# Stage 1 written out without its loop, and the first sweep of stage 2 joined to the warm blocks

**Trace summary.** How to read it: one execution, slowest core, us unless ns; L and a number is a source line. 1 busy time by engine, 2 the same in 40 slices (tenths; PEclk the granted TensorE clock), 3 DMA queues, 4 the chain that set the end, 5 groups by cost and what they waited for, 6 DMA issues and landing times. The chain is left out here.

```text
span 7109.3 us, 116781 instructions
## 1 busy us (share of the span) xinstructions
PE 6409.4 (90%) x33294; PEld 4564.9 (64%) x33294; DVE 6336.0 (89%) x14185; ACT 5796.9 (82%) x11641; POOL 3193.4 (45%) x1925
## 2 busy tenths in 40 slices
PE   7999899898989989899898998988999689999998
PEld 5666566565655556566555665656566478888887
DVE  7999999999999999999999999999999756666664
ACT  8999899898989989899898998989999555555554
POOL 4555555555555555555555555555555300000000
PEclk9999999999999999999999999999999899999999
DMA  6888788787878878788788887878888668888887
GB/s 139 170 174 173 166 174 174 161 177 165 179 169 173 174 170 172 165 174 173 167 173 171 178 172 163 173 167 171 173 173 172 137 157 202 202 202 202 202 201 157
DMA packets 1067109, 1232.39 MB, mean 173 GB/s; under 512 B 86608, under 2 KB 902736, under 8 KB 1033808
## 3 DMA queue, kind: packets, MB, share of 16 engines
q0 software_dynamic: 165888, 671.16, 50.1%
q1 hardware_dynamic: 900688, 554.81, 29.7%
HBM read 284.13 MB, written 270.53 MB: 78 GB/s over the span
## 5 line engine op out<-in xcount | busy, mean ns | idle before, releaser
L280 PE MATMUL ps_add<-prod_a,ident 128*128 128x512 f32 x1024 | 600.5, 671 | 310.1 <-DVE prod_b L878 306.6
L1233 ACT ACTIVATE y_t<-ps_z,vec 128x256 f32<-128x256 f32 x1056 | 499.3, 473 | 456.9 <-PE ps_z L1167 456.9
L1310 DVE TENSOR_TENSOR out_half<-x_block,ps_out 128x512 f32<-128x512 f32 x512 | 351.2, 687 | 485.2 <-PE ps_out L1135 475.9
L1139 PE MATMUL ps_z<-ln_t,ws_t 128*128 128x256 f32 x2112 | 628.0, 379 | 1.4 <-ACT ln_t L1212 1.4
L1167 PE MATMUL ps_z<-y_t,v_t 128*128 128x256 f32 x2104 | 627.5, 380 | 0.0
L475 POOL TENSOR_TENSOR rstd_x<-var,minus_half 128x16 f32<-128x16 f32 x128 | 489.8, 3827 | 301.3 <-DVE var L727 301.3
L484 POOL TENSOR_TENSOR rstd_x<-var,minus_half 128x16 f32<-128x16 f32 x128 | 482.4, 3769 | 263.3 <-DVE var L727 263.3
L1297 DVE TENSOR_SCALAR ln_block<-x_block,norm 128x128 f32<-128x128 f32 x2112 | 578.0, 341 | 13.6 <-DMA x_block<-x_dram 9.3
L286 PE MATMUL ps_add<-xn,ident 128*128 128x512 f32 x1024 | 506.4, 618 | 88.7 <-DVE prod_a L746 56.8
L280 PE MATMUL ps_add<-prod_b,ident 128*128 128x512 f32 x1024 | 580.4, 651 | 0.0
L499 POOL TENSOR_TENSOR det<-forget 128x1024 f32<-128x1024 f32 x128 | 302.1, 2361 | 531.3 <-DVE k_coef L740 531.3
(11 more groups left out here) (236 smaller groups left out, 19958.7 us busy)
## 6 DMA issues: line engine op xcount, KB each, us to landing
x_block<-x_dram SPq DMA_DIRECT2D x264, 512.0 KB, 5.9
x_row<-in_x_dram SPq DMA_DIRECT2D x256, 512.0 KB, 5.8
soft<-soft_relu POOLq DMA_DIRECT2D x128, 1024.0 KB, 7.2
x_row<-prod_a POOLq DMA_DIRECT2D x256, 512.0 KB, 5.3
x_row<-inp_vec POOLq DMA_DIRECT2D x256, 512.0 KB, 5.2
x_dram<-x_row SPq DMA_DIRECT2D x128, 1024.0 KB, 6.0
out_dram<-out_half SPq DMA_DIRECT2D x1024, 128.0 KB, 3.1
forget_sum<-forget POOLq DMA_DIRECT2D x128, 512.0 KB, 11.4
```

The costliest lines, as they stand in the source:

```text
L280: last = nc.tensor.matmul(psA[bank][:, :, :], ident[:, :], four(t, g), start=t is terms[0], stop=t is terms[-1])
L1139: nc.tensor.matmul(psZ[g][t % 2][:, 0:HALF], ws_t[:, :], LNT[n_slot % 2][:, chunks(g), t, :], start=True, stop=False)
L1233: nc.scalar.activation(Y[slot % 2][:, chunks(g), t, :], psZ[g][t % 2][:, 0:HALF].rearrange("p (j b) -> p j b", b=NB), ACT.Sigmoid, bias=ve ...
```

**Timings so far.**

| what | value |
| --- | --- |
| median of three runs | 7111.9 us |
| profiled execution, its own time | 7111.34 us |
| its span in the trace | 7109.3 us |
| mean granted TensorE clock | 0.973 |
| busy: TensorE / VectorE / ScalarE / GpSimd | 90% / 89% / 82% / 45% |
| stage 1 (0 to 5655 us): TensorE / VectorE busy | 5022.22 / 5440.28 us |
| set-up of stage 2, warm blocks, head of the sweep (5655 to 5739 us): TensorE / VectorE busy | 48.23 / 37.42 us |
| sweep (5739 to 7109.3 us): TensorE / VectorE busy | 1338.92 / 858.34 us |
| start of the last computing instruction (line 1350, the verdict of the sweep) | 7085.86 us |

**Computes.**

```python
# layer: x = x + conv(ln_c(x)); t = tokens(x); t = t + ffn(ln_t(t))
# conv: gates from the normalised x, then 16 steps of a linear recurrence per pixel
forget_gate = sigmoid(x_ri @ Wf + bf + 2.0)
input_gate  = sigmoid(x_ri @ Wi + bi)
delta       = softplus(x_ri @ Wd + bd) * 0.1
def step(h_state, _):
    h_r, h_i = h_state
    Ah_r = Ar * h_r - Ai * h_i
    Ah_i = Ar * h_i + Ai * h_r
    return ((fg_r * Ah_r + inp_r, fg_i * Ah_i + inp_i), None)
(h_r, h_i), _ = scan(step, h0, None, length=16)
# ffn: batch-normed projection, then a recurrence over all 16384 tokens of an image
Wx = einsum('bti,hi->bth', x, W)
Wx = ((flat - mean) * rsqrt(var + BN_EPS) * gamma + beta).reshape(B, T, H)
def step(yt, wx_t):
    yt = sigmoid(wx_t + yt @ Vt)
    return (yt, yt)
_, ys = scan(step, y0, swapaxes(Wx, 0, 1))
```

**Modification.** Stage 1's helper `rows` writes out all 132 passes, with no hardware loop. In stage 2, sweep 0 is written out right after the warm blocks, with `k` a constant, and the loop goes on from sweep 1. The loads of its first two blocks are issued with those of the warm blocks, and TensorE, ScalarE and VectorE treat the warm blocks and the sweep as one series: warm block n normalises block n+2 and turns in block n+1, also across the seam. The first wait on `flag_set` stands behind sweep 0.

```diff
--- before.py
+++ after.py
@@ -190,12 +190,7 @@
 
             def rows(eng, row):
 
-                for r in range(1 * 10):
-                    row(r, r % 10)
-                with eng.Fori(1, ROWS // 10) as i:
-                    for m in range(10):
-                        row(10 * i + m, m)
-                for r in range(ROWS // 10 * 10, ROWS + LAST_DEPTH):
+                for r in range(ROWS + LAST_DEPTH):
                     row(r, r % 10)
 
             def fixed(r):
@@ -983,6 +978,7 @@
             def sweeps(eng, sweep):
 
                 sweep(None)
+                sweep(0)
                 eng.wait_ge(flag_set, 1)
 
                 with eng.Fori(0, SWEEPS // INNER) as outer:
@@ -991,13 +987,20 @@
                         with eng.Fori(0, INNER) as inner:
                             again = eng.value_load(flag[0:1, 0:1], min_val=0, max_val=1)
                             with eng.If(again == 1):
-                                k = outer * INNER + inner
+                                k = outer * INNER + inner + 1
                                 sweep(k)
-                                eng.wait_ge(flag_set, k + 2)
+                                eng.wait_ge(flag_set, k + 1)
                                 eng.sem_inc(verdict_seen, 1)
 
             def fixed(n):
                 return isinstance(n, int)
+
+            def follows(k):
+
+                return k is not None and fixed(k)
+
+            def ends(k, n, ahead):
+                return k is not None and fixed(n) and n + ahead >= BLOCKS
 
             def chunks(g):
 
@@ -1012,7 +1015,7 @@
 
                 def sweep(k):
                     def source(n):
-                        return n + (BLOCKS - WARM_BLOCKS) if k is None else n
+                        return (n - WARM_BLOCKS) % BLOCKS if k is None else n
 
                     def load_norms(n, slot):
                         if not (k is None and n == 0):
@@ -1031,14 +1034,14 @@
                                          blocks_v[bass.ds(source(n), 1), :, j:j + LOAD_CHUNKS].rearrange("o p j c -> p (o j) c")).then_inc(x_block[h], 16)
 
                     if k is None:
-                        for n in range(WARM_BLOCKS):
+                        for n in range(WARM_BLOCKS + 2):
                             load_norms(n, n)
                             for h in range(2):
                                 load(n, n, h)
                         return
                     sp.wait_ge(ln_block, q_of(k, 0))
                     sp.sem_inc(sync_step, 1)
-                    for n in range(4):
+                    for n in range(2 if follows(k) else 0, 4):
                         load_norms(n, n + WARM_BLOCKS)
                         for h in range(2):
                             load(n, n + WARM_BLOCKS, h)
@@ -1120,7 +1123,7 @@
                     if not (k is None and n == 0 and g < 2):
                         pe.wait_ge(lnt_copied, at - 1)
                     if g == 1:
-                        ahead = q_of(k, n) + (1 if fixed(n) and n + 1 >= n_blocks(k) else 2)
+                        ahead = q_of(k, n) + (1 if ends(k, n, 1) else 2)
                         pe.wait_ge(norm_copied, ahead)
                     for j in range(4):
                         last = nc.tensor.transpose(psI[g % 2][:, j, :], LN[slot % 2][:, 4 * g + j, :], ident[:, :])
@@ -1142,16 +1145,17 @@
                     if k is None:
                         pe.wait_ge(start_set, 1)
                     slot0 = 0 if k is None else WARM_BLOCKS % 4
-                    for n in range(2):
-                        turn_norms(k, n, slot0 + n)
-                    for g in range(GROUPS):
-                        turn_in(k, 0, slot0, g)
-                    pe.wait_ge(lnt_copied, GROUPS * (q_of(k, 0) + 1))
-                    for g in range(2):
-                        input_part(slot0, g, 0)
+                    if not follows(k):
+                        for n in range(2):
+                            turn_norms(k, n, slot0 + n)
+                        for g in range(GROUPS):
+                            turn_in(k, 0, slot0, g)
+                        pe.wait_ge(lnt_copied, GROUPS * (q_of(k, 0) + 1))
+                        for g in range(2):
+                            input_part(slot0, g, 0)
 
                     def steps(n, slot):
-                        is_last = fixed(n) and n == n_blocks(k) - 1
+                        is_last = ends(k, n, 1)
                         is_first = fixed(n) and n == 0
                         gi = go = 0
                         for t in range(SB):
@@ -1171,7 +1175,7 @@
                                     if g == 0:
                                         pe.wait_ge(lnt_copied, GROUPS * (q_of(k, n) + 2))
                                     input_part(slot + 1, g, 0)
-                                if t == NORM_AT and g == 0 and not (fixed(n) and n + 2 >= n_blocks(k)):
+                                if t == NORM_AT and g == 0 and not ends(k, n, 2):
                                     turn_norms(k, n + 2, slot + 2)
                                 if g == 0 and not is_last:
                                     for _ in range(IN_AT[t]):
@@ -1214,13 +1218,14 @@
 
                 def sweep(k):
                     slot0 = 0 if k is None else WARM_BLOCKS % 4
-                    for n in range(2):
-                        copy_norms(k, n, slot0 + n)
-                    for g in range(GROUPS):
-                        copy_in(k, 0, slot0, g)
+                    if not follows(k):
+                        for n in range(2):
+                            copy_norms(k, n, slot0 + n)
+                        for g in range(GROUPS):
+                            copy_in(k, 0, slot0, g)
 
                     def steps(n, slot):
-                        is_last = fixed(n) and n == n_blocks(k) - 1
+                        is_last = ends(k, n, 1)
                         is_first = fixed(n) and n == 0
                         gi = 0
                         if k is not None and not (fixed(n) and n < 2):
@@ -1310,13 +1315,13 @@
                         TT(o, XT[slot % 4][:, 4 * g:4 * g + 4, :], psO[g % 2][:, :, :], ALU.add).then_inc(added, 1)
 
                     slot0 = 0 if k is None else WARM_BLOCKS % 4
-                    for n in range(2):
+                    for n in range(0 if follows(k) else 2):
                         for g in range(GROUPS):
                             normalise(n, slot0 + n, g)
 
                     def period(n, slot):
 
-                        ahead = not (fixed(n) and n + 2 >= n_blocks(k))
+                        ahead = not ends(k, n, 2)
                         behind = k is not None and not (fixed(n) and n == 0)
                         if behind:
                             add(n - 1, slot + 3, 0)
@@ -1338,7 +1343,6 @@
                     end = Y[last_slot % 2][:, 0:CHUNKS - 1, SB - 1, :]
                     if k is None:
                         V.tensor_copy(START[:, 1:CHUNKS, :], end).then_inc(start_set, 1)
-                        V.memset(flag[:, 0:1], 1).then_inc(flag_set, 1)
                         return
                     TT(NEXT[:, 1:CHUNKS, :], end, START[:, 1:CHUNKS, :], ALU.subtract).then_inc(check_step, 1)
                     v.wait_ge(check_step, 2 * k + 1)
```

**Effect.** Faster: a run takes 1.4% less time than it did.

The kernel takes 7005.45 us (median of four runs, 7003.78 to 7007.36) against 7107.64 us before: a ratio of 0.9857, 95% interval 0.9841 to 0.9872. The forecast was 7022 us, in a range of 7000 to 7056. The profiled executions differ by 107.5 us (7109.3 to 7001.8).

The account below looks back on a forecast made before the run. The prediction took VectorE to bound stage 1 and TensorE the sweep, which stays. It summed 7111.9 - 66 (stage 1) - 21 (seam) - 3 (tail) = 7022 us, range 7000 to 7056.

Parts of the forecast that it names:

- the stall is VectorE's own jump: Stage 1, loop's back edge: VectorE sits 5.65 us waiting only for its own instructions, on the path as it has no slack.
- straight code runs without such stalls: Stage 1: the written-out stretches at both ends of the loop show no stall like the 5.65 us one.
- The forecast's rival: Stage 1: instruction fetching stalls straight code too, 1 us in each of 110 rows, whole kernel 7132 us; slower given 0.03.
- stage 1's term: Stage 1, rows 11 to 117: removing ten back edges saves 72 us, taken as 66 because clean rows vary.
- The seam: Stage 2, before the sweep: 25.9 us of block 0 preparation moves into the warm blocks, costing 3 to 5; net 21 saved.
- The tail: After the last verdict, remaining loop turns: two fewer tests of the flag save 3 us of the 23 until the end.

Follow-up runs that it names:

- the stage 2 part alone: The kernel after, but all engines run stage 1 in the loop of ten passes as in the kernel before: 7075.94 us, ratio 0.9948.

**Why the prediction was right, and which term was too small.**

**The main cause.** The kernel became faster by 102 us mainly because stage 1 no longer jumps back. In the two profiled executions stage 1, from image row 11 to row 117, gives 82.3 of the 107.5 us between them. In the loop, ten image rows, those with a back edge in them, took 494.8 us together; written out, the same ten take 427.2: 67.6 us. VectorE sets the pace there (busy for 337.1 of 345 us within a turn of the loop). At such an edge its next instruction came 2.9 to 7.1 us after its branch, 1.8 to 1.9 us after the start of a fetch of code, and at seven of the ten its arithmetic stood still for 4.4 to 5.7 us before the first instruction of the body. With a loop of two turns and fifty passes in its body, one edge in place of ten, the kernel took 7026.8 us against 7005.5 without any: 8.9 us were lost at the one edge and 15.1 elsewhere in stage 1.

**That the stall is VectorE's own jump.** The forecast read a 5.65 us stall before the first instruction of VectorE's loop body and took it for the price of the back edge. That is right where the loss lies, but it holds only together with the other engines. With VectorE alone in the loop the kernel took 7028.7 us, 23 over the straight one, and VectorE's gap was 2.8 to 3.1 us at each edge. With all the others in the loop and VectorE straight it took 7043.4 us, 38 over. All together cost about 82 in stage 1. The jumps make each other dearer: with TensorE's jump beside VectorE's the kernel took 7055.9 us, and VectorE's gap was 6.3 to 7.0 us at four edges of ten. The traces show how. With TensorE's jump some 10 us ahead, VectorE's branch often comes later, after GpSimd has issued a transfer of 1024 KB. At all 21 edges where that issue was 0.9 to 2.2 us ahead of VectorE's branch, VectorE's code packet started only 2.9 to 5.4 us after the branch. At all 20 where it was 0.3 to 0.4 us ahead, it started after 1.0 to 1.4 us. That the fetch waits for this transfer is the plain reading of this order; no run moved the transfer to prove it.

**That straight code runs without such stalls.** The forecast's rival was that the stall belongs to fetching instructions, and that a long straight program stalls for them as often, at 7132 us. The stall is such a fetch, but one that the jump calls for; the straight program does not meet it. The first arithmetic instruction of VectorE's pass had 38.3 us of idle time before it in eight places in the loop, and has none in the 128 passes written out. The Trainium skill, page "Runtime: NRT & Kernel Launch", section "Instruction fetch mechanics", says that prefetch of code is sequential and that a taken branch whose target lies outside what is held must first have it fetched by DMA. This case agrees: straight code shows no such idle time, and in each gap after TensorE's or VectorE's jump back over ten passes a packet of code is fetched, at a cost of 6.4 us on average for TensorE. What follows from it for near targets agrees too: GpSimd's jump took 0.3 us with ten passes in the body and 2.6 us with fifty. The section gives no price for such a jump; the gaps of 2.4 to 7.3 us are those of these traces. Straight code is not wholly free of such losses: 18 of its 106 rows, each with a fetch of TensorE's queue 9.5 to 13.5 us after the row's start, take some 0.8 us longer than the rest.

**The size of stage 1's term: the term that was too small.** The forecast had 66 us for it, and it was 82.3. Two things made it small. It took 43.05 us as the pace of a written-out row, from eleven rows, where 106 straight rows gave 42.96. That 0.09 us times 106 is 9.8 us, and lifts its own 72.5 to the 82.3 measured. And it then cut 72 to 66 for the scatter of single rows, though nothing in the profile asked for it. Of the 82.3 us, 67.6 are at the edges and 14.7 are not, while the forecast put all of its excess down to the ten edges. That its 66 lies so near the 67.6 is luck. The other 15 us stay with one edge and 100 passes in loop form (15.1 us). With VectorE alone in the loop they are absent, with TensorE in it they are there. They are not an even cost of each pass: they lie in rows of 43.4 us and more among rows of 42.7. In the loop most of these contain a fetch of TensorE's code 9.5 to 13.5 us after the row's start, and rows with such a fetch are more frequent there (42 of 96, against 18 of 106 written out).

**The seam.** This is the place between stage 2's warm blocks and its sweep, where the sweep's first block used to be prepared after the starts were copied. The forecast said 25.9 us less there, 3 to 5 more in the warm blocks, 21 net. It was 25.8 less and 4.2 more, 21.6 net. With stage 1 left in its loop the rest of the change alone took 7075.9 us, 30 less than the 7105.7 of the kernel before beside it, with an interval of 23 to 50. The copy of the starts, for which VectorE had waited 30.7 us before, still waits 6.3 us: there was room for the loads and the normalising.

**The tail.** From the last verdict to the end the forecast took 3 us for two tests of the flag fewer, and it was 3.1. But the tail holds a risk that the forecast did not see. With stage 1 alone written out the kernel took 7065.4 us, not 7026, because ScalarE spent 8.3 us in place of 1.2 in each of its last empty turns, with 19 fetches of code in four of them, and reached the final barrier 37.8 us after the others.

**What to carry to other kernels.**

A hardware loop with a long body can cost a fetch of code at every back edge; here TensorE's and VectorE's did with ten passes in it, and GpSimd's jump became slow only with fifty. Read it in the trace as the time from the branch to the next instruction, for each engine, and compare the rows that hold an edge with those that do not: the engine without slack pays most of it. Do not add up the engines' prices one by one, as a fetch can come to lie behind a large transfer, and look which transfers start just before the branch. Writing the passes out, or more of them per turn, takes it away, as long as straight code runs on without stalls in the same trace. After any change of code size look at the very end too: empty turns of a control loop became some seven times dearer here with the same source, after an edit to what stands ahead of them.

**What was not expected of the hardware.**

The price of one engine's jump depends on the others: VectorE's gap is 2.8 us alone, 5.65 on average with all, 4.56 with TensorE, and it is long exactly where a transfer of 1024 KB was issued 0.9 us or more before the branch. The same few instructions of an empty turn cost ScalarE 1.2 us in the kernel before and 8.3 in a program that differs from it only ahead of them. And the kernels with all engines in the loop scatter more: 7096.7 to 7120.8 us before and 7062.6 to 7091.4 with the stage 2 part alone, against 7003.8 to 7007.4 for the straight one, some 4 us. Since single edges cost from 2.4 to 11 us in one execution (rows of 45.1 to 53.7 us), this is where such scatter can come from.
